# A recommender tower: all ten one-hot tables also in the first chunk

**Trace summary.** One profiled execution on the slowest core, in us unless ns is written; L12 is line 12 of the kernel. 1 busy time (PEld: TensorE's weight loads), 2 busy tenths in 40 slices (PEclk: granted clock), 3 DMA queues, 4 the chain that ended last, 5 costly groups with the idle time before them and its releaser, 6 DMA issues.

```text
span 384.6 us, 14359 instructions
## 1 busy us (share of the span) xinstructions
PE 338.5 (88%) x6283; PEld 318.8 (83%) x6283; DVE 245.0 (64%) x285; ACT 161.7 (42%) x321; POOL 261.7 (68%) x276
## 2 busy tenths in 40 slices
PE   1577687968999999999999999999899999986876
PEld 0565577857999999999989999999899999975875
DVE  3599397795777676777668577767577767510222
ACT  2354362463435444453336334534345343643221
POOL 5787787777777777777777777777777777740300
PEclk9999698998999999999999999999999999999769
DMA  7989576444454354545444545445554543431200
GB/s 185 251 179 254 114 236 149 117 113 121 118 130 118 98 146 98 138 98 142 108 103 121 129 120 120 118 92 144 104 141 98 143 98 97 110 92 21 62 4 1
DMA packets 52549, 46.45 MB, mean 121 GB/s; under 512 B 32802, under 2 KB 44358, under 8 KB 52488
## 3 DMA queue, kind: packets, MB, share of 16 engines
q1 hardware_dynamic: 40478, 20.93, 22.4%
q0 software_dynamic: 8576, 17.20, 18.3%
q10 hardware_dynamic: 3434, 7.41, 7.0%
HBM read 38.68 MB, written 6.82 MB: 118 GB/s over the span
## 4 chain that ended last, share of the span: by engine, by line
PE 73%; POOL 11%; issue 6%; DMA 4%; DVE 4%; ACT 1%; ACTq 1%; DVEq 0%
PE ps_hot L412 34%; PE ps_g L438 13%; POOL rows L391 11%; PE ps_xt L423 7%; PE ps_m L443 7%; PE ps_m L444 6%; PE ps_m L445 6%; DVE onehot L649 3%; DMA ids_b<-ids_rows 2%; DMA rows<-tbl,idx_sb 1%; PE ps_m L477 1%; DMA idx_sb<-idx 1%; ACTq L318 1%; ACT G L538 1%; DVE w_lo L699 1%
## 5 line engine op out<-in xcount | busy, mean ns | idle before, releaser
L391 POOL DMA_INDIRECT rows<-tbl,idx_sb x262 | 257.3, 982 | 83.3 <-issue 77.8
L649 DVE TENSOR_TENSOR onehot<-ids_b,ps_row 125x1024 fp32r<-125x1024 int32 (+1 forms) x175 | 196.2, 1154 | 56.3 <-DMA ids_b<-ids_rows 29.1
L412 PE MATMUL ps_hot<-onehot,tab_hi 125*128 125x256 f32 x658 | 117.6, 300 | 11.5 <-DVE onehot L649 11.0
L412 PE MATMUL ps_hot<-onehot,tab_lo 125*128 125x256 f32 x658 | 109.7, 287 | 2.3 <-DVE tab_lo L704 1.9
L412 PEld LDWEIGHTS ps_hot<-onehot,tab_hi 125*128 125x128 f32 x658 | 93.2, 197 | 13.6 <-issue 8.2
L412 PEld LDWEIGHTS ps_hot<-onehot,tab_lo 125*128 125x128 f32 x658 | 93.3, 195 | 2.7 <-DVE tab_lo L704 2.6
L438 PE MATMUL ps_g<-X 128*26 128x26 f32 x4096 | 57.4, 194 | 11.8 <-DVE w_lo L699 3.2
L438 PEld LDWEIGHTS ps_g<-X 128*26 128x26 f32 x4096 | 46.8, 106 | 25.1 <-issue 7.2
L531 ACT COPY X<-ps_xt 128x512 f32<-128x512 f32 (+1 forms) x66 | 44.1, 668 | 54.0 <-PE ps_xt L423 52.4
L538 ACT COPY G<-ps_g 128x208 f32<-128x208 f32 x64 | 21.3, 332 | 86.0 <-PE ps_g L438 85.4
L521 ACT COPY X<-ps_hot 128x256 f32<-128x256 f32 x77 | 53.7, 698 | 6.9 <-PE ps_hot L412 6.8
(11 more groups left out here) (41 smaller groups left out, 179.5 us busy)
## 6 DMA issues: line engine op xcount, KB each, us to landing
ids_b<-ids_rows SPq DMA_DIRECT2D x77, 128.0 KB
z_dram<-G SPq DMA_DIRECT2D x16, 416.0 KB, 3.1
rows<-tbl,idx_sb POOLq DMA_INDIRECT x262
tab_raw<-tbl ACTq DMA_DIRECT2D x7, 448.0 KB
tab_raw<-tbl ACTq DMA_DIRECT2D x3, 560.0 KB
dense_x<-dense_t SPq DMA_DIRECT2D x8, 128.0 KB
w_raw<-w_pairs ACTq DMA_DIRECT2D x3, 256.0 KB, 3.3
w_raw<-w ACTq DMA_DIRECT2D x2, 256.0 KB, 4.3
```

The source lines that it names most:

```text
L391: pool.indirect_dma_start(rows[:, k % RS, i, :], None, cold_tables[q], bass.IndirectOffsetOnAxis(ap=idx_sb[:, T, q - Q0:q - Q0 + 1], axis= ...
L412: last = nc.tensor.matmul(acc, w[0:KP, K0[q] + k, :], onehot[0:KP, n % OH, k - k0, :], start=(k == 0 and w is tab_hi), stop=(k == KT[q] - ...
L649: nc.vector.tensor_tensor(onehot[0:KP, n % OH, 0:k1 - k0, :], ids_b[0:KP, tn % IDS:tn % IDS + 1, :].broadcast_to([KP, k1 - k0, CHUNK]), ps ...
```

**Starting point.**

| | before |
|---|---|
| time, median of 3 | 388.22 us (386.26 to 391.71) |
| time of the profiled execution | 386.39 us |
| its span | 384.6 us |
| TensorE matmul busy | 338.5 us (88%) |
| VectorE busy | 245.0 us (64%) |
| ScalarE busy | 161.7 us (42%) |
| GpSimd busy | 261.7 us (68%) |
| gathers | 262 |
| one-hot pieces | 175 |
| moved by DMA | 46.45 MB |

**Reference program.**

```python
e = jnp.stack([tbl_0[ids[:, 0]], tbl_1[ids[:, 1]], ..., tbl_25[ids[:, 25]]], axis=1)
all_vecs = jnp.concatenate([dense_proj[:, None, :], e], axis=1)      # 2048 x 27 x 128
interactions = jnp.einsum('bnd,bmd->bnm', all_vecs, all_vecs)
rows, cols = np.triu_indices(27, k=1)
z = jnp.concatenate([dense_proj, interactions[:, rows, cols]], axis=1)
h = jnp.concatenate([z, dense_proj], axis=1)
h = jnp.maximum(h @ W_top1 + b_top1, 0.0)                            # 607 -> 512
h = jnp.maximum(h @ W_top2 + b_top2, 0.0)                            # 512 -> 256
y = h @ W_top3                                                       # 256 -> 1
```

**Change tried.** The first chunk has ten hot tables as all the others. Period 0 then has 23 pieces in place of 14, and the gathers of periods 0 and 1 fall from 19 each to 16 each, in four batches in place of five. The splits of the three late tables move from period 1 into period 0, in front of their pieces; their loads are issued at slots 2, 4 and 6 in place of 7, 9 and 11. The four batches of period 0 are turned over the first 18 of its 23 slots.

```diff
-HOT = (7,) + (NH,) * (CHUNKS - 1)
+HOT = (NH,) * CHUNKS
...
+XT_SPAN = 18
...
-LATE_PERIOD, LATE_AT = 1, {2: 7, 5: 8, 8: 9}
-LATE_LOAD_AT = {7: 7, 9: 8, 11: 9}
-W_LOAD_AT = {3: 0, 4: 1, 6: 2, 7: 3, 9: 4, 10: 5}
+LATE_LOAD_AT = {2: 7, 4: 8, 6: 9}
+W_LOAD_PERIOD, W_LOAD_AT = 1, {3: 0, 4: 1, 6: 2, 7: 3, 9: 4, 10: 5}
...
-        out.setdefault((b + 1) * slots(T) // n - 1, []).append(b)
+        out.setdefault((b + 1) * (slots(T) if T > 0 else XT_SPAN) // n - 1, []).append(b)
...
-                    if c <= 1 and part == 0:
+                    if c == 0 and part == 0:
                         pe.wait_ge(hot_hi_ready if w is tab_hi else hot_lo_ready, q + 1)
...
-                    if T == LATE_PERIOD and s in LATE_AT:
-                        hot_hi(LATE_AT[s])
-                    if T == LATE_PERIOD and s in W_LOAD_AT:
+                    if T == W_LOAD_PERIOD and s in W_LOAD_AT:
                         load_w(act, W_LOAD_AT[s])
...
-                    if T == LATE_PERIOD and s - 1 in LATE_AT:
-                        hot_lo(LATE_AT[s - 1])
```

**Predicted.** GpSimd's gathers were taken to bound the kernel until 63.4 us, then TensorE, with VectorE leading the third period. Most of the 7.7 us saved stops at VectorE, leaving 1.7 us: 388.2 - 1.7 = 386.5 us, range 381.5 to 391.

**After the run.** Change in run time: +1.3%.

| | before | after |
|---|---|---|
| time, median | 387.24 us (386.25 to 391.71, 4 runs) | 392.36 us (390.24 to 396.61, 4 runs) |
| span of the profiled execution | 384.6 us | 388.8 us |
| VectorE busy | 245.0 us | 253.8 us |
| GpSimd busy | 261.7 us | 254.9 us |
| VectorE idle for ids, whole span | 29.1 us | 35.1 us |

The ratio is 1.0128 (95% interval 1.0069 to 1.0187): slower by about 5 us, where 1.7 us of gain had been forecast.

What follows compares the result with a forecast made beforehand.

Steps and rivals of the forecast that it cites:

- The gathers' gain: TensorE's wait for gathered rows: six gathers fewer free 7.7 us, moving the landing from 63.4 to about 55.7 us.
- VectorE takes it back: VectorE's work of 64.25 us: 9.4 us of added pieces less 6.5 us of idle time puts it at 64.8 us.
- The wait for ids: VectorE's 2.32 us wait for ids before its work of 64.25 us, assumed hidden in the new order.
- TensorE "enters the third period a little earlier": Start of the third period: TensorE enters a little earlier but VectorE leads it to the end; no size given.
- The 7.2 us of added matmuls: 60 added hot matmuls on TensorE, 0.12 us each, claimed to fit into its idle time there.
- The remaining 1.7 us of gain: Small idle time of VectorE in the third period, taken as the whole gain: 388.2 to 386.5 us.
- The strongest way to the other side: First period: three late tables delayed by gathers on shared DMA engines, three waits, no gain, about 394 us; no separate chance.

**Why the prediction was wrong.**

The main cause of the measured loss: the change ends the first period 8 us later (its pair products start at 48.58 us in place of 40.46), that delays their store in the Sync queue by 5.5 us (56.18 against 50.67 us), and the id rows for the one-hot pieces, queued behind the store, are issued 6.9 us later, so that VectorE, which leads the next stretch, stands idle 6.63 us where it stood 0.31 us before. With six id buffers in place of four and two id rows put ahead of the store the changed kernel took 386.41 us, beside 386.86 us for the kernel before; with the store alone held back, to 57.76 us, the kernel before took 390.85 us.

- **The gathers' gain.** Forecast: six gathers fewer free 7.7 us at TensorE's wait for gathered rows at 63.4 us. Right in kind: TensorE's 12.6 us of idle time for gathered rows, over the whole kernel, went to 0.4 us.
- **VectorE takes it back.** Forecast: nine added pieces, 9.4 us, less 6.5 us of idle time filled, put VectorE at the work it did at 64.25 us at 64.8 us if no wait for ids comes between. That is 2.9 us later than the 61.9 us at which VectorE was free before, and it is about right: with six id buffers and two id rows ahead of the store, so that no wait for ids comes between, VectorE added the dense weights at 65.63 us in the changed kernel and at 62.39 us in the kernel before, 3.2 us apart.
- **The wait for ids: the step that failed.** The forecast took the 2.32 us wait for ids at 64 us to be hidden in the new order. The three waits for ids around it, 0.31, 2.32 and 0.82 us before, became 6.63, 0.81 and 0.41 us, 4.4 us more in sum. The rows of before showed that this wait existed, and not what made it. The forecast didn't ask what stood in front of those id rows in their queue, nor what releases that: a store whose start is tied to the end of period 0. So the longer first period, taken as free because it filled waits, was paid for through another queue.
- **TensorE "enters the third period a little earlier".** This missed too: it turned the last batch of gathered rows of the second period at 64.06 us, before at 63.41 us. Between 48.58 and 64.06 us it worked nearly without a gap, so the end of the first period sets that of the second, and the forecast had not asked when the first ends. The 7.2 us of added matmuls did fit into idle time, as only 0.7 us was lost up to there.
- **The remaining 1.7 us of gain** were the idle time of VectorE in the third period. With the ids out of the way the changed kernel is 0.5 us below the kernel before, inside an interval of 0.4% to either side. No gain is shown. In the kernel before, too, a fourth period that began 1.8 or 4.5 us earlier, by early ids alone, did not end the kernel measurably earlier (387.54 and 386.68 us).
- **The strongest way to the other side.** Forecast as late tables in the first period, about 394 us. The size was near, the mechanism was not: in the changed kernel VectorE waits for a table's high part once in the first period, 2.3 us, and for none of the three late tables.

**What to carry to other kernels.**

When work is moved into an early stage, list every in-order queue that waits for the end of this stage, and what is queued behind that wait: a small transfer that shares the queue is late with it, here by 6.9 us, though nothing ties it to the stage. A wait that the trace shows as short is not safe to call hidden before its releaser's own releaser is known. An experiment that removes such a wait is to be checked in the trace, as here the wait moved to the next id row and grew from 6.63 to 9.07 us; its median alone, 391.17 us, would have spoken against the right theory.

**What the runs showed of the hardware.**

Issuing many small transfers took long in sum: 20 loads of at most 13 KB took the Sync queue 9.06 us in the changed kernel with two id rows ahead of the store, 0.45 us each. The id row behind them was in use 3.4 us after its own issue, so its place in the queue cost it more than its transfer. The Trainium skill, page "DMA: Bandwidth & Descriptors", section "Issuing engines are not separate DMA queues", says that starting transfers on several engines saves only the sequencer's time, "usually small relative to the DMA itself". For a single transfer the trace agrees, 0.45 us beside 3.4 us; for 20 in a row the issue was the larger part.

The landing of the 416 KB store of the first period's pair products took 3.6 us (50.67 to 54.31) in the kernel before, 4.8 us (56.18 to 60.94) in the changed one, and 7.0 us (57.26 to 64.24) in the changed kernel with two id rows ahead of it. This spread was not traced to a cause.
